# Layer 3 and the output rows of the experts on 64x64 tiles, with the PSUM banks shared out anew

## What was changed

Layer 3 is cut into matmuls on 64x64 tiles: the two row halves of the contraction go to two banks, and VectorE adds both to the residual in two steps. The output rows are made by eight 64x64 products with an identity for each batch, each batch in a bank of its own, and ScalarE and VectorE read the two banks in two instructions each. The last group keeps the former shapes. For this, layer 1 has two banks (0 and 1) where it had four, but for step 3, which uses the first pair, and the other six banks form three pairs in turn. The waits follow the new order of the banks. Left out of the diff are a semaphore, the last group's code on ScalarE and VectorE (that of before, with its bank), and small shifts of the waits ahead of the gates' matmuls.

```diff
--- before.py
+++ after.py
@@ -129,8 +129,8 @@
         q_bank, p_bank, w_bank = (0, 1), (2, 3), (4, 5)
         r_bank, f_bank, par_bank = (6, 7), 7, 0
-        z1_ring = (0, 1, 2, 3)
-        pairs_of_banks = ((4, 5), (6, 7))
+        z1_banks = (0, 1)
+        pairs_of_banks = ((2, 3), (4, 5), (6, 7))
         x_loaded = [[sem(f"x_loaded{i}_{h}") for h in range(2)] for i in range(2)]
         wg_loaded, dft_loaded, const_loaded = sem("wg_loaded"), sem("dft_loaded"), sem("const_loaded")
...
@@ -182,28 +182,32 @@
         def turns(s):
-            return s + max(0, (s - 2) // EP) + (s > 8) + (s > 12)
+            if s < EP:
+                return (1, 2, 1, 2)[s]
+            return s - EP + 2 * ((s - 2) // EP) + (s > 8) + (s > 12)
+        def z1_bank(s, j):
+            return pairs_of_banks[0][j] if s == 3 else z1_banks[j]
         def z2_bank(s, j):
-            return pairs_of_banks[turns(s) % 2][j]
+            return pairs_of_banks[turns(s) % 3][j]
+        def gate_bank(s):
+            return pairs_of_banks[(turns(s) + 1) % 3][0]
+        def t_banks(n):
+            return pairs_of_banks[(turns(NS - 1 if n == NF - 2 else EP * n + 9) + 1) % 3]
         def y_banks(n):
-            return pairs_of_banks[(turns(EP * n + 1) + 1) % 2]
-        def gate_bank(s):
-            return pairs_of_banks[(turns(s) + 1) % 2][0]
-        t_last, y_last = pairs_of_banks[(turns(NS - 1) + 1) % 2]
-        t_end = pairs_of_banks[turns(NS - 1) % 2][0]
-        def t_bank(n):
-            return t_end if n == NF - 1 else t_last if n == NF - 2 else y_banks(n + 2)[0]
-        def y_bank(n):
-            return y_last if n == NF - 1 else y_banks(n + 1)[1]
+            return pairs_of_banks[(turns(EP * n + 5) + 2) % 3]
+        y_end, t_end = z1_banks
         block = ctx.enter_context(nc.Block())
@@ -412,7 +416,7 @@
                         act.wait_ge(z2_mm, 2 * (s - 2) + j + 1)
                     rows = scb[:, :, 0, :] if j == 0 else swp[:, :, :]
-                    nc.scalar.activation(h1[:, s % 2, j, :], bank[z1_ring[(2 * s + j) % 4]][:, :], ACT.Relu,
+                    nc.scalar.activation(h1[:, s % 2, j, :], bank[z1_bank(s, j)][:, :], ACT.Relu,
                                          bias=rows[:, 1, ep:ep + 1], scale=rows[:, 0, ep:ep + 1]).then_inc(h1_done, 1)
             def exponent(hf):
@@ -471,8 +475,11 @@
                 act.wait_ge(yt_mm, n + 1)
                 if n >= 1:
                     act.wait_ge(var2_done, n)
-                nc.scalar.activation(sqf[:, :, :], bank[t_bank(n)][:, :].rearrange("p (a b) -> p a b", a=HALF_FT),
-                                     ACT.Square).then_inc(sqf_done, 1)
+                for j in range(2):
+                    last = nc.scalar.activation(sqf[:, :, D * j:D * j + D],
+                                                bank[t_banks(n)[j]][:, 0:HALF_FT * D].rearrange("p (a d) -> p a d",
+                                                                                                a=HALF_FT), ACT.Square)
+                last.then_inc(sqf_done, 1)
             def out_root(n):
                 act.wait_ge(var2_done, n + 1)
...
@@ -724,7 +734,10 @@
                 dve.wait_ge(x1b_done, n + 1)
                 if n >= 2:
                     dve.wait_ge(yt_mm, n - 1)
-                nc.vector.tensor_tensor(y_sb[:, n % 2, :], bank[y_bank(n)][:, :], x1b[:, n % 2, :], ALU.add).then_inc(y_done, 1)
+                rows = y_sb[:, n % 2, :]
+                nc.vector.tensor_tensor(rows, bank[y_banks(n)[0]][:, :], x1b[:, n % 2, :], ALU.add).then_inc(y_half, 1)
+                dve.wait_ge(y_half, n + 1)
+                nc.vector.tensor_tensor(rows, rows, bank[y_banks(n)[1]][:, :], ALU.add).then_inc(y_done, 1)
             def out_variance(n):
                 dve.wait_ge(sqf_done, n + 1)
@@ -739,10 +752,12 @@
                 dve.wait_ge(rstd2_done, n + 1)
                 if n >= 2:
                     dve.wait_ge(stored[n % 2], 16 * (n // 2))
-                nc.vector.tensor_tensor(o_ln[:, n % 2, :, :, :].rearrange("p j t d -> p t j d"),
-                                        bank[t_bank(n)][:, :].rearrange("p (t j d) -> p t j d", t=HALF_FT, j=2),
-                                        rstd2[:, :, :].unsqueeze(3).broadcast_to((128, HALF_FT, 2, D)),
-                                        ALU.mult).then_inc(o_ready, 1)
+                for j in range(2):
+                    last = nc.vector.tensor_tensor(o_ln[:, n % 2, j, :, :],
+                                                   bank[t_banks(n)[j]][:, 0:HALF_FT * D].rearrange("p (t d) -> p t d",
+                                                                                                   t=HALF_FT),
+                                                   rstd2[:, :, j].unsqueeze(2).broadcast_to((128, HALF_FT, D)), ALU.mult)
+                last.then_inc(o_ready, 1)
             for s in range(NS):
                 n, ep = s // EP, s % EP
...
@@ -1014,15 +1039,17 @@
                 if s == 0:
                     pe.wait_ge(q_done, 4 * NG)
                     pe.wait_ge(w1_dup, 1)
-                if s == 1:
+                if s == 3:
                     pe.wait_ge(o_done, 4 * NG)
                 for j in range(2):
                     i = 2 * s + j
-                    if i >= 4:
+                    if s == EP:
                         pe.wait_ge(h1_done, i - 3)
+                    elif s and s != 3:
+                        pe.wait_ge(h1_done, i - 1)
                     for e2 in range(2):
-                        last = mm(bank[z1_ring[i % 4]][ROWS[e2 ^ j], :], w1_s[ROWS[j], 2 * ep + e2, :],
+                        last = mm(bank[z1_bank(s, j)][ROWS[e2 ^ j], :], w1_s[ROWS[j], 2 * ep + e2, :],
                                   x1_t[ROWS[j], p, FT * c2:FT * c2 + FT])
                     last.then_inc(z1_mm, 1)
@@ -1039,17 +1066,26 @@
                     i = 2 * s + j
                     pe.wait_ge(h1_done, i + 1)
-                    if n and ep == 3 and j == 0:
-                        if n == 1:
-                            pe.wait_ge(lg_done, 2)
-                        else:
-                            pe.wait_ge(o_ready, n - 1)
-                    elif n and ep == 3:
-                        pe.wait_ge(y_done, n)
-                    elif (n and ep == 2) or s in (9, 13):
+                    if s in (2, 3, 9, 13):
+                        pe.wait_ge(h2w_done, i - 3)
+                    elif s == EP:
+                        pe.wait_ge(h1_done, 2 * 3 + j + 1)
+                    elif n and ep == 0:
+                        pe.wait_ge(y_done, n - 1)
+                    elif n and ep == 1:
+                        pe.wait_ge(h2w_done, i - 5)
+                    elif n and ep == 2:
                         pe.wait_ge(h2w_done, i - 1)
-                    elif s >= 2:
-                        pe.wait_ge(h2w_done, i - 3)
+                    elif n == 1:
+                        pe.wait_ge(lg_done, 2)
+                    elif n:
+                        pe.wait_ge(o_ready, n - 1)
                     for e2 in range(2):
                         last = mm(bank[z2_bank(s, j)][ROWS[e2], :], w2_s[ROWS[e2 ^ j], 2 * ep + e2, :],
                                   h1[ROWS[e2 ^ j], s % 2, j, :])
@@ -1057,30 +1093,54 @@
             def layer3(n):
-                pe.wait_ge(h2w_done, 2 * (EP * n + EP) + 2 if n < NF - 1 else 2 * NS - 2)
+                if n == 1:
+                    pe.wait_ge(gt_done, 2)
+                elif n == 2:
+                    pe.wait_ge(wbo_done, 2)
+                else:
+                    pe.wait_ge(h2w_done, 2 * (EP * n + EP) + 2)
                 for ep in range(EP):
                     pe.wait_ge(h2w_done, 2 * (EP * n + ep) + 2)
                     for j in range(2):
-                        last = mm(bank[y_bank(n)][ROWS[j], :], wo_c[:, ep, :], h2w[:, n % 2, j, ep, :], start=(ep == 0),
+                        for r in range(2):
+                            last = mm(bank[y_banks(n)[r]][ROWS[j], :], wo_c[ROWS[r], ep, :], h2w[ROWS[r], n % 2, j, ep, :],
+                                      start=(ep == 0), stop=(ep == EP - 1))
+                last.then_inc(y_mm, 1)
+            def layer3_end():
+                pe.wait_ge(h1_done, 2 * NS - 1)
+                for ep in range(EP):
+                    pe.wait_ge(h2w_done, 2 * (NS - EP + ep) + 2)
+                    for j in range(2):
+                        last = mm(bank[y_end][ROWS[j], :], wo_c[:, ep, :], h2w[:, 1, j, ep, :], start=(ep == 0),
                                   stop=(ep == EP - 1))
                 last.then_inc(y_mm, 1)
             def out_rows(n):
                 pe.wait_ge(y_done, n + 1)
-                if n == 0:
-                    pe.wait_ge(gt_done, 2)
-                elif n == 1:
-                    pe.wait_ge(wbo_done, 2)
+                if n < 2:
+                    pe.wait_ge(h2w_done, 2 * (EP * n + 8) + 2)
                 elif n < NF - 2:
```

(55 more changed lines are left out.)

## The computation

```python
def attn(s, Q, E):
    qs = einsum('bti,hij->bhtj', s, Q)
    Omega = einsum('bhtj,buj->bhtu', qs, s) * tril(ones((n_t, n_t)))
    es = einsum('hij,buj->bhui', E, s)
    return einsum('bhtu,bhui->bti', Omega, es)

def ffn(x, ...):                                   # 8 experts, all widths 64
    w = softmax(mean(x, axis=0) @ Wr + br)         # gates per token, mean over the batch
    h = relu(_bn(einsum('bfd,edh->bfeh', x, W1) + b1, g1, be1, m1, v1))
    h = relu(_bn(einsum('bfeh,ehk->bfek', h, W2) + b2, g2, be2, m2, v2))
    y = einsum('bfeh,ehd->bfed', h, Wo) + bo
    return einsum('bfed,fe->bfd', y, w)

h = tokens(x, W)            # real FFT of 16-long patches, times W: (8, 1024, 64)
h = layernorm(h + attn(h, Q, E))
h = layernorm(h + ffn(h, ...))
```

## Baseline

| what | value |
|---|---|
| median of 3 runs | 337.5 us |
| the profiled execution's own time | 337.88 us |
| its span in the profile | 336.1 us |
| PE busy | 324.3 us, 97% of the span |
| DVE busy | 211.8 us, 63% |
| ACT busy | 173.9 us, 52% |
| POOL busy | 57.0 us, 17% |
| chain that ended last | PE 37%, DVE 3%, ACT 1%, issue 1% of the span |
| granted TensorE clock, 225 to 325 us | 1.00 of full |

### Its profile

How to read it: one execution, slowest core, us unless ns; L and a number is a source line. 1 busy time by engine, 2 the same in 40 slices (tenths; PEclk the granted TensorE clock), 3 DMA queues, 4 the chain that set the end, 5 groups by cost and what they waited for, 6 DMA issues and landing times. The chain is left out here.

```text
span 336.1 us, 11588 instructions
## 1 busy us (share of the span) xinstructions
PE 324.3 (97%) x5025; PEld 224.3 (67%) x5025; DVE 211.8 (63%) x365; ACT 173.9 (52%) x310; POOL 57.0 (17%) x129
## 2 busy tenths in 40 slices
PE   8799999999999999999999999999999999999992
PEld 3589998987988888899677866875433333333431
DVE  0323338638677788777677865666757657667763
ACT  1223463345456665555567536645728647554731
POOL 0000020314122332232122221200040100110100
PEclk9999999999999999999999999999999999999999
DMA  7999973000000000000000013000000510000001
GB/s 209 395 394 391 401 281 112 5 18 18 4 2 2 5 2 5 3 2 4 2 2 4 2 57 76 4 2 0 2 0 4 157 33 1 33 31 33 2 31 62
DMA packets 10629, 23.45 MB, mean 70 GB/s; under 512 B 4892, under 2 KB 7236, under 8 KB 9556
## 3 DMA queue, kind: packets, MB, share of 16 engines
q1 hardware_dynamic: 8098, 21.56, 17.8%
q10 hardware_dynamic: 2482, 1.16, 1.4%
HBM read 20.58 MB, written 2.13 MB: 68 GB/s over the span
## 5 line engine op out<-in xcount | busy, mean ns | idle before, releaser
L777 PE MATMUL bank<-x_sb,a_w 64*64 64x256 f32 (+1 forms) x1024 | 56.9, 371 | 1.8 <-DMA x_sb<-in_x 1.8
L719 DVE SCALAR_TENSOR_TENSOR h2w<-bank,nb,w_bc 128x512 f32<-128x512 f32 x64 | 44.7, 746 | 17.8 <-PE bank L777 17.4
L777 PEld LDWEIGHTS bank<-x_sb,a_w 64*64 64x64 f32 x1024 | 48.8, 133 | 8.2 <-issue 2.5
L389 ACT ACTIVATE w_t<-bank 128x512 f32<-128x512 f32 x63 | 34.3, 595 | 32.5 <-PE bank L777 32.5
L570 DVE TENSOR_TENSOR o_sb<-bank,dup 128x512 f32<-128x512 f32 x64 | 41.2, 686 | 7.0 <-PE bank L777 6.1
L415 ACT ACTIVATE h<-bank,scb 128x512 f32<-128x512 f32 x32 | 25.0, 780 | 30.2 <-PE bank L777 30.1
L364 ACT ACTIVATE s_t<-bank 64x256 f32<-64x256 f32 x32 | 19.8, 618 | 38.2 <-PE bank L777 37.9
L777 PE MATMUL bank<-h,w_s 64*64 64x512 f32 x256 | 38.2, 596 | 0.5 <-ACT h L415 0.3
L525 DVE COPY s_t<-bank 64x256 f32<-64x256 f32 x32 | 19.4, 605 | 29.7 <-PE bank L777 29.4
L777 PE MATMUL bank<-x_t,w_s 64*64 64x512 f32 x256 | 37.1, 596 | 0.0
L777 PE MATMUL bank<-s_t,q_w 64*64 64x256 f32 x512 | 36.8, 383 | 0.0
(11 more groups left out here) (106 smaller groups left out, 377.2 us busy)
## 6 DMA issues: line engine op xcount, KB each, us to landing
x_sb<-in_x SPq DMA_DIRECT2D x8, 1152.0 KB, 9.7
x_sb<-in_x SPq DMA_DIRECT2D x8, 896.0 KB, 12.8
w_bc<-w_dram SPq DMA_DIRECT2D x4, 512.0 KB, 6.6
result<-o_ln SPq DMA_DIRECT2D x8, 256.0 KB, 2.1
g_bc<-in_L_ffn_g ACTq DMA_DIRECT2D x1, 256.0 KB, 18.1
s_bc<-in_L_ffn_v ACTq DMA_DIRECT2D x1, 256.0 KB, 21.8
wg<-in_L_tok_W ACTq DMA_DIRECT2D x2, 72.0 KB
wg<-in_L_tok_W SPq DMA_DIRECT2D x2, 72.0 KB
```

The lines of the kernel that those rows point to most:

```text
L389: nc.scalar.activation(dst, bank[w_bank[j]][:, :].rearrange("p (k h t) -> p k h t", k=2, h=HP), ACT.Copy).then_inc(w_done, 1)
L719: nc.vector.scalar_tensor_tensor(h2w[:, n % 2, j, ep, :], bank[z2_bank(s, j)][:, :], nb2[:, ep:ep + 1], w_bc[:, ep, cols], ALU.max, ALU.mu ...
L777: return nc.tensor.matmul(o, lhs_t, rhs, start=start, stop=stop, skip_group_check=True)
```

## Forecast, written ahead of the run

The prediction took TensorE, busy 97% of the span, to bound the expert stage. It added 9 us of layer 1 waits to 337.5 us and took off 2 us for the tile shapes: 344.5 us, range 338 to 351.

## Measured

Slower: a run takes 1.9% more time than it did.

The changed kernel takes 343.94 us (median of 4 runs, 343.64 to 345.38), the kernel before 337.38 us beside it (337.14 to 340.07): 6.56 us more, ratio 1.0187, 95% interval 1.0137 to 1.0238. The profiled execution took 343.64 us, with a span of 341.8 us.

What follows compares the result with a forecast made beforehand.

Steps and rivals of the forecast that it cites:

- The main cause: Expert stage: with two banks for four, each half of layer 1 waits for the same half's eviction one step earlier; 9 us lost.
- The size per group: Waits of layer 1 in a group of four steps: 0.8 + 0.2 + 0.2 = 1.2 us lost.
- the first wait: Layer 1's second half may start no sooner than 291.5, where the whole layer started at 290.66; about 0.8 us.
- a loop of 1.9 us: Later layer 1 waits: 1.07 start to eviction + 0.78 + 0.05 = 1.9 us, 0.2 over the step's 1.72.
- layer 1 behind layer 3 does not wait: Layer 3 hides layer 1's wait for its bank once in four steps.
- The number of groups: Groups that lose to layer 1's waits: 7.5 at 1.2 us each, making 9 us over the kernel.
- The gain of the shapes: Layer 3 and output rows on 64x64 tiles: net gain 0.3 us for each of seven groups, 2 us.
- its 0.5 for the switches: Tile-size switches around layer 3 and the transposes: said to cost some 0.5 us per group of four steps.
- the estimate of 0.9: Output rows: thirty-two 64x64 passes replacing four transposes take 0.9 us, 0.2 more than now.
- The 0.2 us read ahead of the transposes: Kernel before: about 0.2 us lost ahead of the output-row transposes, counted among the costs of tile-size switches.
- The way to the other side: Layer 1's halves stagger, layer 2 fills the wait, only the switches' gain remains: about 335 us; faster by over 1% given 0.11.

## Review

### Why the prediction was right, and which of its terms were off

The forecast was 344.5 us (338 to 351), slower; the kernel measured 343.94 us against 337.38.

**The main cause** was named: layer 1 got two banks where it had four, so each half of a step's layer 1 waits until ScalarE has evicted the same half of the step before. Two runs show it. With that one thing done to the kernel before (the two-bank kernel below), it took 345.14 us against 337.4. With the changed kernel's evictions of layer 1 cut to 128 of 512 columns (the rest of h1 left as it was), it took 335.27 us, while the same cut gave the kernel before only 1.1 us (336.33). In the time from the first layer 3 to the last transposes the ring of two banks cost 91.31 - 83.58 = 7.73 us by itself.

**The size per group.** The prediction said that a group of four steps loses 1.2 us: 0.8 for the first wait and 0.2 for each of the next two, out of a loop of 1.9 us (1.07 for layer 1, 0.78 for its eviction, 0.05 between them). Measured, with the two banks alone, it is 1.36 us in a group of the middle (11.38 to 12.74). The loop is right, with 1.94 and 1.95 us between starts, and so is it that layer 1 behind layer 3 does not wait (3.59 us after layer 3's start, 3.58 before). The split is not: the first wait holds layer 1 back by only 0.28 us, since its first half goes ahead, and the lag of the second half is paid at the end of the group, as 0.62 us before the large transposes start.

**The number of groups** put the sum of the loss off most. Taken as 7.5, which made 9 us, the groups that lose are six: 1.10 and 1.17 us in the first two, 1.36 or 1.37 in each of the next four. Before the first layer 3 nothing was lost: from the second step's layer 1 to that layer 3 it is 16.93 us before (229.55 to 246.48) and 16.99 with two banks (229.18 to 246.17). (Layer 1 of the first step stands earlier, at 221.71 us before, among the last rounds of attention.) In the last group it is 12.35 and 12.34 us, both times from the seventh layer 3 to the last transposes. So 7.7 us stand where 9 were forecast.

**The gain of the shapes.** The prediction gave 0.3 us per group to the switches of tile size that go away, 2 us in all. The terms it named, 0.14 us in layer 3 and 0.2 ahead of the transposes, less 0.2 for the small passes, make 0.14 us per group and not 0.3: its 0.5 for the switches was not derived. Between the two-bank kernel with the old shapes and the changed one the gain is 0.31 us for a group (12.74 to 12.43) and 1.5 us in the stage (91.31 to 89.80); the medians say 1.2 us. This holds the third pair of banks as well; with the output rows alone put back to transposes in the changed kernel a group takes 12.59 us, so about half of the 0.31 is theirs. That the size came out was luck, as the reason was only half right. With the evictions of layer 1 cut short, where no half lags, a group is 11.29 us with the old shapes and 11.24 with the new. There the thirty-two small passes take 0.89 us where the transposes take 0.68 (the estimate of 0.9 was right), layer 3 takes 3.44 where it took 3.58, and the gap of 0.11 us ahead of the transposes (292.84 - 291.87 - 0.86, the time of eight passes) goes: the sum is near nothing. (The 0.2 us read ahead of the transposes in the kernel before was thus only half a switch; 0.09 of it goes with the short evictions.) The small passes gain where the halves are staggered: they begin 0.24 us before the last of layer 2, in quarters that are free, while the transposes wait. They win back part of a loss that the change itself makes.

The Trainium skill, "TensorEngine Tiling (Array Packing)", Key Properties, says that tiles operate independently and that a change of tiling mode drains the engine. The traces fit this: in the two-bank kernel the evictions of the two halves start 0.68 us apart and layer 1 follows them half by half, and with short evictions the gaps at the two outer switches are 0.11 and 0.14 us (3.58 for layer 3 against 3.44) and go to 0.00 when all is 64x64.

**The way to the other side**, that layer 2 would fill the wait and leave 335 us, happened only in its first part. The halves do stagger, but layer 1 of the next step stands ahead of layer 2 in the queue: with the two banks alone, no pass of layer 2 fills the time up to 292.55, when layer 1 gets its first bank; those of the step before start behind it, from 293.43. The 335.27 us measured with the short evictions meet these 335 by luck: 1.1 us of the 2.1 (from 337.4) is what short evictions give the kernel before as well, and of the other 1.0 only 0.2 lies in the stage from the first layer 3 on, where the switches go.

So 9 - 2 = 7 us was forecast and 7.7 - 1.5 = 6.2 us found in the stage (6.56 in the medians). The mechanism was right; that the sum came so close is in part luck, since both terms were too large, and the loss itself was too small per group and counted in too many groups.

### What to carry to other kernels

Before giving banks away, count the loop of the stage that loses them: matmul start to eviction, plus the eviction, plus the hand-over (here 1.9 us) must fit in the time until the engine comes back to that bank (here 1.72 us); one step's pair of banks was just too little, and two pairs were enough. With evictions of 128 columns it did fit: 1.11 + 0.46 + 0.05 = 1.62 us, and layer 1 on two banks kept its pace of 1.72. Compare with that what the banks buy, measured without the wait: here about 1.0 us (0.2 in the stage, 0.8 ahead of it) against 7.7 us. And where halves of the array wait for different evictions, look for the lag of the later half ahead of the next instruction that needs the whole array (here 0.62 us).

### What the runs showed of the hardware that was not expected

TensorE's busy time hides a half-empty array. In the four steps of the two-bank kernel it is busy 8.38 of 8.48 us, while as many passes take 7.12 us in the kernel before, which comes second here:

```profile
290.50:298.98 8.48, 8.38 (x67) 3.24 (x65) 4.92 (x7) 5.75 (x8) 1.27 (x1) 1.00 0.10 33
...
287.17:294.29 7.12, 7.12 (x67) 2.66 (x65) 4.92 (x7) 5.16 (x8) 1.27 (x1) 1.00 0.12 39
```

As passes on different quarters overlap, the busy time counts TensorE as busy as long as any quarter streams. The Trainium skill, "Perfetto Trace Analysis", Identifying the Most-Contended Engine, says that TensorE's matmul busy share is not a good measure of how near it is to its peak, and this trace agrees: 99% busy while the same work takes 1.19 times as long. The spacing of the starts shows the loss at once (1.94 us against 1.72), and so does the busy time of layer 1 alone (37.1 us before, 48.5 after the change).

TensorE's starts in the trace also don't follow the program's order across quarters. Six small passes of the output rows start at 284.73 in the changed kernel, ahead of two passes of layer 2 that start at 284.97 and come earlier in the program.
